# One pass of 24 steps instead of four turns of six in the two edge loops of a graph network kernel

## The chip, the cores and the metric

The kernel runs on one core of a Trainium2 chip. The metric is the device time of one execution in microseconds, as the median of several runs; smaller is better. The engines named here are TensorE (PE for matmuls, PEld for its weight loads), VectorE (DVE), ScalarE (ACT), GpSimd (POOL) and SyncE (SP). Each runs its own stream of instructions and waits for others at semaphores.

## The reference, cut to what matters

The program is two layers of a graph network with a dense stage behind each, on 3125 nodes of 256 features and 50000 edges. The edges come sorted by destination.

```python
edge_index = jnp.stack([src, dst])
x = x + _L0_gnn_ref(_layernorm(x), w, b, edge_index, edge_weight)   # edge phase 0
x = x + _L0_ffn_ref(_layernorm(x)[None], ...)[0]
x = x + _L1_gnn_ref(_layernorm(x), edge_index, w, a_src, a_dst, b)  # edge phase 1
x = x + _L1_ffn_ref(_layernorm(x)[None], ...)[0]
```

Layer 0 gathers for each edge the rows of both its nodes, computes a hyperbolic distance from their dot product and their norms, scales the far row by it and adds the result to the node at the other end (`segment_sum`). Layer 1 is attention with four heads: for each edge a score from two numbers, a running maximum and an exponential by source node, and a weighted sum of the far rows. The dense stages are small mixtures of experts.

## The kernel before, in words

The nodes stand in 25 blocks of 125. A preparation stage sorts the edges into items of 512 edges of one block, and four items (2048 edges, 16 tiles of 128) make one step. There are NH = 31 steps in each of the two edge phases.

In edge phase 0 a step of VectorE (`edges0`) starts with `local_nodes0` for the step after the next (line 1532), then computes a coefficient for each edge of the step in some 40 small operations on 128x16 numbers (lines 1589 to 1641, ScalarE answers one logarithm), builds the weighted one-hot matrix (line 1644), and between these takes the dot products of the next step's tiles (line 1556) and adds finished sums (line 1655). TensorE (`edges0` of its own) multiplies one-hot matrices with node rows (line 740) and with gathered far rows (line 750). ScalarE makes the one-hot matrices two steps ahead. In edge phase 1 a step of VectorE (`edges1`) makes the running maxima (`own_tops`, lines 1662 to 1681; line 1672 runs once in a step), scores and messages (`weigh`), maxima of the next step's tiles (line 1713) and sums (line 1723); TensorE does sums (line 720), scores (lines 780, 821, 825) and transposes, and a few matmuls whose result nobody reads (`keep_busy`, line 788). GpSimd issues the gathers of far rows from DRAM (lines 586 and 610), 16 in a step, two or three steps ahead. SP loads each step's edge list.

The 31 steps of VectorE, TensorE and ScalarE are laid out by `edge_steps`, which each of them calls once in each phase with its own body: step 0 is written out, then a hardware loop (`engine.Fori`) runs TURNS = 4 turns of six written-out steps (1 to 24), then steps 25 to 30 are written out. In the loop the step's number is a register expression, `it * 6 + u`, from which waits and addresses are computed; in a written-out step it is a constant. Six is the smallest number of steps after which all buffer slots repeat. `Count` keeps the totals of two semaphores (`own` and `asked`) through the loop: it is told how many signals one turn makes. The loops of GpSimd (six steps a turn in phase 0, three in phase 1) and of SP (three) are separate.

Of the kernel before, what the change touches and what calls it, by code (L numbers as in the profile page):

```python
# [33 lines left out]
NH = NI // IPH  # L34
# [17 lines left out]
STEPS0, STEPS1, STEPS_X0 = 29, 15, 25  # L52
# [36 lines left out]
        self.base, self.n = self.start, 0  # L89

TURNS = (NH - 4) // 6

def edge_steps(engine, body, *counts):

    body(0, 0, lambda k, by=3: k // by, NH - 1)
    with engine.Fori(0, TURNS) as it:
        for c, per in counts:
            c.enter(it, per)  # L100
        for u in range(1, 7):
            body(it * 6 + u, u % 6, lambda k, by=3, u=u: it * (6 // by) + (u + k) // by, 4)
    for c, per in counts:
        c.leave(TURNS, per)
    for n in range(1 + 6 * TURNS, NH):
        body(n, n % 6, lambda k, by=3, n=n: (n + k) // by, NH - 1 - n)

# [16 lines left out]
def gnn_moe_kernel(nc, x, src, dst, edge_weight, g0_w, g0_b, sW1, sb1, sW2, sb2, sW3, sb3, eW1, eb1, eW2, eb2,  # L125
# [8 lines left out]
    with ctx:  # L134
# [517 lines left out]
        def _(pe):  # L652
# [389 lines left out]
            pe.wait_ge(S["parts_ready"], 1)  # L1042
            near_rows(0, 0, range(T), block_regs(0), first=True)
            edge_steps(pe, edges0)
            for k in (2, 3):
                sums0(NH - 1, NH - 1, k)
# [15 lines left out]
            pe.wait_ge(S["turn1_read"], 8)  # L1062
            scores_by_node(0, 0, range(T))
            edge_steps(pe, edges1)
            for k in range(IPH):
                sums1(NH - 1, NH - 1, k)
# [6 lines left out]
        def _(act):  # L1073
            asked = Count()
# [48 lines left out]
            def near_norms(n, slot, tiles):  # L1123
                for j in tiles:
                    act.wait_ge(S["dot_mm"], n * T + (j + 1))
                    copy(nd[slot % 3][:, j:j + 1], bank[1 + j % 5][:, D:D + 1]).then_inc(S["nd_read"], 1)
# [39 lines left out]
            def own_nodes1(n, slot, first=False):  # L1166

                act.wait_ge(S["local1_ready"], n + 1)
                if first:
                    act.wait_ge(S["table1_written"], 16)  # L1170
                else:
                    act.wait_ge(S["hot1_ready"], n)
                for j in range(T):
                    last = act.activation(distance1[:, j, :], iota_row[:, :], ACT.Abs, scale=-1.0,  # L1174
                                          bias=local1[slot % 3][:, j:j + 1])
                last.then_inc(S["dist_ready"], 1)
                act.wait_ge(S["dist_ready"], n + 1)
                if not first:
                    act.wait_ge(S["sum1_mm"], (n - 1) * IPH)
                act.activation(hot_e[slot % 2], distance1, ACT.Relu, scale=-1.0, bias=1.0).then_inc(S["hot1_ready"], 1)  # L1180
# [76 lines left out]
            near_norms(0, 0, range(5))  # L1257
            serve(lambda: act.activation(ball2[:, 3:4], ball2[:, 1:2], ACT.Tanh))
            near_norms(0, 0, range(5, T))
            edge_steps(act, edges0, (asked, 6))  # L1260
            act.wait_ge(S["zeros_ready"], 1)
            act.dma_start(x_sorted.rearrange("(t p) f -> p t f", p=128), zeros.unsqueeze(1).to_broadcast([128, XT, D + 1]))\
               .then_inc(S["xs_cleared"], 16)
# [22 lines left out]
                for q in range(IPH):  # L1286
                    pens(n, q, 2 + 5 * n + q, (2 + 5 * n + q) % 2)
            own_nodes1(0, 0, first=True)
            edge_steps(act, edges1, (asked, 12))
            for b in range(NB):  # L1290
                act.wait_ge(S["block_turned"], b + 1)
                if b >= 4:
# [20 lines left out]
        def _(dve):  # L1313
            own, asked = Count(), Count()

            def do(ins, meanwhile=None):

                ins.then_inc(S["dve_step"], 1)
                count = own.next()
                if meanwhile:  # L1320
                    meanwhile()
                dve.wait_ge(S["dve_step"], count)
# [222 lines left out]
            def item_regs(which, n, items=range(IPH)):  # L1545
                quad = dve.value_load(item_quad[which][0:1, bass.ds(n, 1)], min_val=0, max_val=(NB - 1) * (PACK ** 4 - 1) // (PACK - 1))
                return [dve.snap(quad // PACK ** k % PACK if k else quad % PACK).with_bounds(min_val=0, max_val=NB - 1)
                        for k in items]
# [178 lines left out]
            def own_rows(n, slot, first=False):  # L1727

                dve.wait_ge(S["turn1_read"], 8 if first else n * TU + 7)
                ts(hot_n[slot % 2], pen[slot % 2], 0.0, None, ALU.is_equal).then_inc(S["own_ready"], 1)  # L1730
# [38 lines left out]
                    ball_of_bias()  # L1769
                dot(0, 0, 0, j)  # L1770
            do(dve.memset(rest, 0.0))
            edge_steps(dve, edges0, (own, 6 * STEPS0), (asked, 6))
            for k, b in zip((2, 3), item_regs(0, NH - 1, (2, 3))):
                add_sums0(NH - 1, k, b)
            dve.wait_ge(S["sum_read"], NI + 2)
# [167 lines left out]
            hn, k, rn, un, f = sc[2][:, :], sc[3][:, :], sc[4][:, :], sc[5][:, :], sc[7][:, :]  # L1943
# [134 lines left out]
            far_parts(0, 0, 0)  # L2078
            tops(0, 0, range(T))
            own_rows(0, 0, first=True)  # L2080
            edge_steps(dve, edges1, (own, 6 * STEPS1), (asked, 12))
            for k, b in enumerate(item_regs(1, NH - 1)):
                add_sums1(NH - 1, NH - 1, k, b)
            dve.wait_ge(S["sum1_read"], NH * IPH + 2)
# [108 lines left out]
```

## Time and profile before

| | us |
|---|---|
| median of 3 runs | 2523.57 (2523.51 to 2526.68) |
| the profiled execution | 2520.98 |
| its span, first to last instruction | 2519.2 |
| steps 1 to 24 of edge phase 0 | 159.75 to 688.16 |
| steps 1 to 24 of edge phase 1 | 1551.52 to 2148.85 |

Times in rows are microseconds from the first instruction. "x8" is a count. In a list of waits, "A L1 <- B L2: 8.4, 3, 3.0" says that engine A stood idle before its instructions of line 1 until B's line 2 was done, 8.4 us in total, 3 times, 3.0 at the longest; "issue" in the place of B means that the engine waited for nothing that the profile shows. A "q" behind an engine's name marks its sequencer, which branches and computes registers and is not counted as busy. PEclk is TensorE's granted clock as a share of 2.4 GHz: 1.00 or 0.50, and between them where a stretch holds both.

### The profile page before, as it was taken

The page shows a single profiled execution, that of the slowest core. Times are in us where ns is not written, and L with a number is a line of the kernel's source. Part 1 is how long each engine was busy: PE and PEld are TensorE (multiplying, and loading weights), DVE is VectorE, ACT ScalarE, POOL GpSimd, SP SyncE. Part 2 cuts the span into 40 slices and gives each one's busy share as a digit, 9 for nine tenths or more (in the row PEclk, how much of TensorE's full clock was granted, in tenths as well). Part 3 has the DMA queues.
Part 4 walks back from the last instruction along what each step waited for, and adds up shares of the span by engine and source line. Part 5 has one row for each costly group of instructions (what it writes and reads, how often), then busy time and mean ns, then how long its engine had stood idle before and what let it go on. Part 6 is the DMA issues. An engine that isn't in the chain of part 4 may idle for free. (4 is left out here: it accounts for less than half of the span.)

```text
span 2519.2 us, 42149 instructions
## 1 busy us (share of the span) xinstructions
PE 1698.9 (67%) x9654; PEld 1218.5 (48%) x9655; DVE 1721.4 (68%) x6178; ACT 1106.3 (44%) x3557; POOL 1647.6 (65%) x1505
## 2 busy tenths in 40 slices
PE   2568777778867214048986518888888888885288
PEld 1246555656645113026554406656666666653255
DVE  7887787777866776962224428878878788778442
ACT  2344454544542111212120007777878788763132
POOL 0366676776766888887777866656666667540467
PEclk7777887888877657569786758999999999997695
DMA  4233333333499600000010133333333335873262
GB/s 115 78 98 98 96 100 98 98 100 90 99 79 80 120 2 2 2 2 3 2 3 3 16 92 92 98 82 92 94 90 88 89 94 90 82 75 72 90 134 45
DMA packets 161629, 181.62 MB, mean 72 GB/s; under 512 B 91513, under 2 KB 128795, under 8 KB 161414
## 3 DMA queue, kind: packets, MB, share of 16 engines
q0 software_dynamic: 71680, 141.24, 29.9%
q1 hardware_dynamic: 76290, 24.12, 4.3%
q10 hardware_dynamic: 13444, 13.96, 2.2%
q8 instruction: 68, 1.11, 0.2%
q14 instruction: 147, 1.20, 0.2%
HBM read 153.32 MB, written 28.92 MB: 72 GB/s over the span
## 5 line engine op out<-in xcount | busy, mean ns | idle before, releaser
L586 POOL DMA_INDIRECT work<-table_gnn,small x496 | 489.9, 988 | 311.8 <-issue 260.2
L569 POOL DMA_INDIRECT edges_by_src<-stage_pay,stage_pos x400 | 538.4, 1346 | 122.8 <-issue 117.0
L1713 DVE TENSOR_REDUCE work<-bank 125x4 f32<-125x512 f32 x496 | 305.6, 679 | 72.4 <-PE bank L825 72.1
L750 PE MATMUL bank<-work 128*125 128x257 f32 x992 | 285.8, 444 | 37.8 <-DVE work L1644 37.8
L740 PE MATMUL bank<-acc_all,work 125*128 x992 | 210.5, 311 | 145.4 <-DVE small L1556 145.0
L610 POOL DMA_INDIRECT rows<-table_gnn,work x176 | 174.8, 993 | 127.0 <-PE bank L720 61.0
L750 PEld LDWEIGHTS bank<-work 128*125 128x125 f32 x992 | 211.6, 222 | 81.1 <-DVE work L1644 44.1
L1084 ACT ACTIVATE work<-bank 125x1024 bf16<-125x1024 bf16 (+4 forms) x179 | 103.0, 586 | 312.6 <-PE bank L870 151.1
L821 PE MATMUL bank<-work,ident_n 125*125 125x512 bf16 x496 | 207.5, 418 | 36.8 <-DVE work L1713 36.8
L1556 DVE CUSTOM_DVE_ANT_0 bank<-work,bank 128x256 f32<-128x256 f32 x496 | 200.8, 448 | 46.0 <-DMA work<-table_gnn,small 36.7
L610 POOL DMA_INDIRECT tmp_all<-table_gnn,work x160 | 161.6, 1010 | 84.8 <-issue 50.6
L825 PEld LDWEIGHTS bank<-work,w_l 96*125 96x125 bf16 x1984 | 195.4, 141 | 44.3 <-issue 3.7
L610 POOL DMA_INDIRECT work<-table_gnn,work x160 | 159.7, 998 | 75.3 <-issue 42.4
L740 PEld LDWEIGHTS bank<-acc_all,work 125*128 125x128 bf16 x992 | 95.0, 105 | 225.5 <-DVE small L1556 155.5
L825 PE MATMUL bank<-work,w_l 96*125 96x128 bf16 x1984 | 200.4, 224 | 0.0
L870 PE MATMUL bank<-ident,work 125*128 125x125 f32 x150 | 23.4, 314 | 246.3 <-issue 121.7
L1111 ACT ACTIVATE work<-iota_row,small 128x125 bf16<-128x125 f32 x496 | 149.7, 390 | 63.9 <-DVE small L1532 63.9
L1084 ACT ACTIVATE small<-bank 128x1 f32<-128x1 f32 x496 | 68.3, 169 | 225.6 <-PE bank L740 225.4
L740 PE MATMUL bank<-tmp_all,work 125*128 x496 | 154.6, 312 | 0.0
L1174 ACT ACTIVATE rows<-iota_row,work 128x125 f32<-128x125 f32 x496 | 146.7, 392 | 0.0
L870 PEld LDWEIGHTS bank<-ident,work 125*128 125x128 f32 x150 | 19.7, 163 | 251.1 <-issue 122.1
L923 PE MATMUL bank<-work,w_l 128*128 128x375 f32 (+1 forms) x360 | 112.6, 471 | 15.6 <-ACT work L1225 15.6
(494 smaller groups left out, 3884.3 us busy)
## 6 DMA issues: line engine op xcount, KB each, us to landing
work<-table_gnn,small POOLq DMA_INDIRECT x496
x_by_expert<-work ACTq DMA_DIRECT2D x1, 7196.0 KB, 35.2
tmp_all<-x_by_expert SPq DMA_DIRECT2D x14, 514.0 KB, 4.8
edges_by_src<-stage_pay,stage_pos POOLq DMA_INDIRECT x400, 2.6
table_gnn<-rows ACTq DMA_DIRECT2D x1, 3295.9 KB
table_gnn<-rows ACTq DMA_DIRECT2D x1, 3137.2 KB
x_rows<-in_x_dram SPq DMA_DIRECT2D x1, 3125.0 KB
out_dram<-x_rows SPq DMA_DIRECT2D x1, 3125.0 KB
```

Of the source, the lines that this page charges most:

```text
L569: pool.indirect_dma_start(out=buckets[which], out_offset=bass.IndirectOffsetOnAxis(ap=stage_pos[par][:, c:c + 1], axis=0), in_=stage_pay[p ...
L586: pool.indirect_dma_start(out=far0[slot % 2][:, j, 0:S0], out_offset=None, in_=table0, in_offset=bass.IndirectOffsetOnAxis(ap=ebuf0[slot % ...
L610: pool.indirect_dma_start(out=far1[slot][:, j, :], out_offset=None, in_=table1, in_offset=bass.IndirectOffsetOnAxis(ap=ebuf[slot].bitcast( ...
L740: mm = pe.matmul(bank[1 + j % 5][:, 0:S0], hot_n0[slot % 2][:, j * 128:(j + 1) * 128], parts0[q][:, bass.ds(blocks[j // SUB] * SP, S0)], s ...
L750: mm = pe.matmul(bank[6 + k % 2][0:BN, 0:S0], hot_w[:, j, :], far0[slot % 2][:, j, 0:S0], start=(jj == 0), stop=(jj == SUB - 1))
L821: pe.matmul(to.rearrange("p (h e) -> p h e", h=H), ident_n[:, :], pen[slot % 2][:, j * 128:(j + 1) * 128].unsqueeze(1).to_broadcast([BN, H ...
L825: mm = pe.matmul(to[:, h * 128:(h + 1) * 128], sel_head[:, j % (T // 2) * H + h, 0:BN], ad_T[slot % 2][:, j // (T // 2) * 128:(j // (T // ...
L1084: return act.activation(to, of, ACT.Copy)
L1111: last = act.activation(distance0[:, j, :], iota_row[:, :], ACT.Abs, bias=local0[slot % 3][:, half * HALF + j:half * HALF + j + 1])
L1174: last = act.activation(distance1[:, j, :], iota_row[:, :], ACT.Abs, scale=-1.0, bias=local1[slot % 3][:, j:j + 1])
L1556: dve.tensor_tensor_reduce(out=near, in0=far0[slot % 2][:, j, 0:D], in1=near, scale=1.0, scalar=0.0, op0=ALU.mult, op1=ALU.add, accum_out= ...
L1713: dve.tensor_reduce(tile_max[slot % 2][:, j, :], bank[(slot * T + j) % 3][0:BN, :].rearrange("p (h e) -> p h e", h=H), AX.X, ALU.max).then ...
```

## The change

`edge_steps` writes out 24 steps in the loop's body instead of six, so that the loop runs one turn instead of four. `Count` is told the signals of a turn of 24 steps. The buffer slots stay those of `u % 6`. Steps 0 and 25 to 30 are written out as before, and the loops of GpSimd and SP stay as they are.

```diff
-TURNS = (NH - 4) // 6
+UNROLL = 24
+TURNS = (NH - 4) // UNROLL
...
-        for u in range(1, 7):
-            body(it * 6 + u, u % 6, lambda k, by=3, u=u: it * (6 // by) + (u + k) // by, 4)
+        for u in range(1, UNROLL + 1):
+            body(it * UNROLL + u, u % 6, lambda k, by=3, u=u: it * (UNROLL // by) + (u + k) // by, 4)
     for c, per in counts:
         c.leave(TURNS, per)
-    for n in range(1 + 6 * TURNS, NH):
+    for n in range(1 + UNROLL * TURNS, NH):
         body(n, n % 6, lambda k, by=3, n=n: (n + k) // by, NH - 1 - n)
...
-            edge_steps(act, edges0, (asked, 6))
+            edge_steps(act, edges0, (asked, UNROLL))
...
-            edge_steps(act, edges1, (asked, 12))
+            edge_steps(act, edges1, (asked, 2 * UNROLL))
...
-            edge_steps(dve, edges0, (own, 6 * STEPS0), (asked, 6))
+            edge_steps(dve, edges0, (own, UNROLL * STEPS0), (asked, UNROLL))
...
-            edge_steps(dve, edges1, (own, 6 * STEPS1), (asked, 12))
+            edge_steps(dve, edges1, (own, UNROLL * STEPS1), (asked, 2 * UNROLL))
```

## Rows read from the trace of the kernel before

**Rows 1.** the page's line of busy time, share of the span and instructions

```profile
PE 1698.9 (67%) x9654; PEld 1218.5 (48%) x9655; DVE 1721.4 (68%) x6178; ACT 1106.3 (44%) x3557; POOL 1647.6 (65%) x1505
```

**Rows 2.** waits of the written-out steps, edge phase 0, 688 to 830 us

```profile
DVE bank L1556 <- DMA work<-table_gnn,small: 34.3, 11, 6.5
```

**Rows 3.** branches of line 98, ns min/median/max, first and last start

```profile
L98 PEldq COMPARE_BRANCH  x8: 79/243/3443, 287.4 to 2143.3; - x8
...
L98 DVEq COMPARE_BRANCH  x8: 55/66/73, 288.8 to 2144.1; - x8
```

**Rows 4.** waits in the loop of edge phase 0, 159.5 to 689 us

```profile
DVE small L1532 <- issue: 8.4, 3, 3.0
```

**Rows 5.** timeline of VectorE, phase 0: start us, us [idle before]

```profile
159.75 0.29 DVE L1589 TENSOR_SCALAR small<-small 128x16 f32<-128x16 f32 x1
...
292.24 0.18 DVE L1532 TENSOR_TENSOR small<-item_base,small 128x16 f32<-128x16 f32 x1 [2.73 <-issue]
...
292.38 0.18 DVE L1589 TENSOR_SCALAR small<-small 128x16 f32<-128x16 f32 x1
...
424.66 0.17 DVE L1589 TENSOR_SCALAR small<-small 128x16 f32<-128x16 f32 x1
...
557.54 0.17 DVE L1589 TENSOR_SCALAR small<-small 128x16 f32<-128x16 f32 x1
...
688.16 0.17 DVE L1589 TENSOR_SCALAR small<-small 128x16 f32<-128x16 f32 x1
```

**Rows 6.** waits in the loop of edge phase 1, 1551 to 2149 us

```profile
PE bank L720 <- issue: 15.1, 6, 3.3
...
DVE work L1540 <- issue: 7.4, 3, 2.6
```

**Rows 7.** timeline of VectorE, starts of steps 1, 4, 6, 9 to 24

```profile
1551.52 0.17 DVE L1672 TENSOR_TENSOR work<-work 125x16 f32<-125x16 f32 x1
...
1622.40 0.23 DVE L1672 TENSOR_TENSOR work<-work 125x16 f32<-125x16 f32 x1
...
1674.46 0.17 DVE L1672 TENSOR_TENSOR work<-work 125x16 f32<-125x16 f32 x1
...
1753.04 0.23 DVE L1672 TENSOR_TENSOR work<-work 125x16 f32<-125x16 f32 x1
...
1824.37 0.24 DVE L1672 TENSOR_TENSOR work<-work 125x16 f32<-125x16 f32 x1
...
1903.18 0.18 DVE L1672 TENSOR_TENSOR work<-work 125x16 f32<-125x16 f32 x1
...
1974.27 0.23 DVE L1672 TENSOR_TENSOR work<-work 125x16 f32<-125x16 f32 x1
...
2053.28 0.24 DVE L1672 TENSOR_TENSOR work<-work 125x16 f32<-125x16 f32 x1
...
2124.63 0.23 DVE L1672 TENSOR_TENSOR work<-work 125x16 f32<-125x16 f32 x1
```

**Rows 8.** stretches of phase 1: us, busy by engine, PEclk, DMA

```profile
1625.40:1632.30 6.90, 6.61 (x21) 4.75 (x22) 3.86 (x11) 5.46 (x22) 5.00 (x5) 0.51 0.40 98
...
1693.70:1697.10 3.40, 0.58 (x3) 0.48 (x3) 1.36 (x3) 3.29 (x9) 0.00 (x0) 1.00 0.09 26
...
1697.10:1704.00 6.90, 4.98 (x13) 3.33 (x12) 3.52 (x24) 1.38 (x3) 0.96 (x1) 0.51 0.02 6
...
1731.30:1734.70 3.40, 3.40 (x11) 2.56 (x9) 3.09 (x8) 2.65 (x11) 2.78 (x3) 0.50 0.46 114
...
1734.70:1847.30 112.60, 94.95 (x724) 69.76 (x723) 94.49 (x285) 92.54 (x313) 73.21 (x73) 1.00 0.36 92
```

**Rows 9.** TensorE's code queue, 160 to 292 us: packets, MB, share

```profile
q8 instruction: 6, 0.10, 0.3%
```

**Rows 10.** timeline of VectorE, L1602 in steps 8 and 25 of phase 0

```profile
316.38 0.18 DVE L1602 TENSOR_TENSOR small<-small 128x16 f32<-128x16 f32 x1 [1.12 <-issue]
...
690.93 0.24 DVE L1602 TENSOR_TENSOR small<-small 128x16 f32<-128x16 f32 x1 [1.01 <-issue]
```

## Prediction

> **What bounds the kernel now.** I read the views in the order from wide to narrow. The busy line of the page [rows 1] names no single bound: VectorE is busy 68% of the span, TensorE 67%, GpSimd 65%. So the question goes to the stretches that the change touches: the 24 loop steps of edge phase 0, of some 528 us and those of edge phase 1, of some 597. The chain of waits that the page follows back from the last instruction covers only the closing expert stage, so I read the list of waits for each loop instead.
>
> In phase 0 a step is a string of small dependent VectorE operations followed by dots and additions; in phase 1 a step goes back and forth between VectorE and TensorE. In neither does a DMA set the pace inside the loop. The steps after the loop are another matter: from step 25 of phase 0 on VectorE waits 34.3 us for gathers [rows 2], but those steps are written out before the change and after it.
>
> Next I looked at the loop's own instructions, which the profile puts on line 98 [rows 3]. Each engine closes a turn with one compare-and-branch; 8 of them per engine, of which 6 jump back and 2 fall through. On VectorE the branch itself takes 0.07 us. On TensorE it takes 0.24 us at the median and up to 3.44 us. That short branch isn't the whole of it on VectorE: the list of waits in phase 0's loop has a group of three, "L1532 waits for issue", 8.4 us together and up to 3.0 us [rows 4]. L1532 is the first operation of a step, three is the number of jumps back, and one of them stands at 292.24 with 2.73 us of idle time [rows 5]. The engine waits for nothing that the profile shows. In phase 1 the same three show as 7.4 us on VectorE's L1540, and TensorE's L720, its first work in a step, has six such waits of 15.1 us [rows 6]. I read these as code that has to be fetched again after a jump back. The fall through at the end of the fourth turn has none of it.
>
> **The change part by part.** It removes three of four passes through the loop's end on three engines in each phase: 18 taken branches, with what follows them. It adds no arithmetic, no DMA, no wait and no semaphore; steps 1 to 24 issue what they did, in the same order, and each queue (SP's loads in turns of three, GpSimd's gathers) has its own loop, which isn't touched. What grows is the code.
>
> *Phase 0.* Two ways to cost the three ends. By the idle rows: 8.4 us [rows 4]. By turns: the starts of steps 1, 7, 13, 19 and 25 [rows 5] give turns of 132.6, 132.3, 132.9 and 130.6 us, 528.4 in all. The first three end in a jump, the fourth doesn't: 2.0 + 1.7 + 2.3 = 5.9 us. The idle rows say more because part of the stall is made up in the step behind it (sums and gathers that arrive meanwhile). I take the middle, 7.2 us, and keep 5.9 and 8.4 as ends.
>
> *Phase 1.* The steps are even here, so a direct count works, on the starts of VectorE's L1672, one per step [rows 7]. Undisturbed steps: 1 to 4 take 70.9 us, 9 to 12 71.3, 15 to 18 71.1, 21 to 24 71.4, so 12 steps make 284.7 us, 23.72 each. The three steps that begin with a jump's step (6 to 9, 12 to 15, 18 to 21) take 78.6, 78.8 and 79.0 us: 236.4 where nine clean steps would be 213.5. So an end costs 7.6 us, more than its stall of some 3.3 us, and three cost 22.9 us. The clock tells the rest [rows 8]. In the stretch from 1693.7, in which TensorE has only 0.58 of 3.4 us of work, the grant is still 1.00 (2.4 GHz); in the 6.9 us behind it it is 0.51 (1.2 GHz); and at 1731.3, a step later, it falls once more to 0.50 for 3.4 us. From 1734.7 to the next end it is 1.00. The stall thus buys two slow pieces, and these go with it.
>
> Not all of that stays won. In the first turn the clock was also at 0.51 from 1625.4 [rows 8], with no branch near: steps 4 and 5 took 52.1 us together [rows 7], 4.6 us above two clean ones. So the loop has such a pair of slow steps by itself. In later turns none shows within the four clean steps before the jump cuts them off. Without jumps, a run of clean steps can reach its own pair: the first came after three clean steps, no run longer than about four is on record, so I expect a period of six or seven steps, and two more pairs in steps 6 to 24. That gives back 9.2 us and leaves 13.7. Ends: none more (22.9), four more (4.4).
>
> A rule of the Trainium skill speaks against all this. Rows first: a branch of 0.07 us on VectorE with 2.73 us of idle time behind it [rows 3, 5]. "Advanced Engine Details and Errata", section Control Flow Timing, gives about 108 ns for a compare-and-branch; an estimate from that page for the six ends is 0.6 us, no measurable change. It prices the instruction alone; the trace disagrees on TensorE, where one branch took 3.44 us [rows 3].
>
> *The longer code.* TensorE's six-step body of phase 0 stays in its buffer now: 6 instruction packets of 16 KB land from 160 to 292 us, while the first turn runs [rows 9], and the same list for 292 to 688 us has none. With 24 steps it must be fetched four times over, 18 packets more. What would a packet cost? The first turn, with its 6 packets, took 132.6 us, the second, with none, 132.3 [rows 5]: 0.3 us for 6, so about 1 us for 18 from above. Nothing from below, since code in sequence arrives ahead of its use. VectorE and ScalarE fetch their code anew in each turn already. I take 0.
>
> *Registers.* The steps still count from a loop register, so waits and addresses are computed as before: nothing. Should a loop of one pass be turned into constants, the nearest rows are L1602's idle time in a loop step, 1.12 us, and in the written-out step 25, 1.01 [rows 10]: 0.11 us, 2.6 us over 24 steps, 5.3 over both phases. I take 0 and keep 5.3 for the lower end.
>
> *Between and behind.* What lies between the phases starts behind phase 0's last sums and gathers, so it moves as a whole; so do the tails, which wait for gathers that are issued earlier by as much.
>
> Sum: 7.2 + 13.7 = 20.9 us. The profiled execution took 2520.98 us (span 2519.2 and 1.8 us around it), the median of the runs is 2523.57, 0.1% above it; I subtract from the median: 2502.7 us.
>
> **The rivals.**
> *The clock stays up* (2493.5): the jump's stall sets up all later slow pairs and the first turn's is a start-up effect. Then 7.2 + 22.9 = 30.1 us. For it: 112.6 us in one piece at 1.00 [rows 8]. Against it: the pair of steps 4 and 5. The Trainium skill's "TensorE: Matmul & The Clock Gate", section Why this matters for your kernels, would side with this rival: it asks only that long idle gaps between matmuls be avoided, and the jump's is the one long gap. The first turn's fall came without one.
>
> *The clock falls more often* (2512.0): four pairs give back 18.5 us, leaving 4.4 + 7.2 = 11.6 us.
>
> *Constants* (2497.4): 5.3 us on top of the forecast.
>
> *The change does nothing* (2523.6, within 0.2%, which is 5 us and about what a measurement of this kernel can tell from no change): what goes is the branch of 0.07 us, and the idle time behind it was cover for something due anyway, a gather or a load, so that a wait for that takes its place. The Control Flow Timing section comes to this time. Against it: turn four of phase 0, without a jump at its end, is the shortest [rows 5].
>
> *Slower* (2562): each further code packet stalls TensorE in phase 0 as a jump does in phase 1, some 3.3 us. 18 packets cost 59 us, less the 20.9 gained: 38 us slower. It decides from 1.2 us a packet on. Against it: the 0.3 us for six above.
>
> **How the numbers follow.** Forecast 0.46, clock stays up 0.20, clock falls more often 0.15, constants 0.08, nothing 0.06, slower 0.05. The first four all end below 2518.5: faster 0.89, same 0.06, slower 0.05. The time is the forecast's, 2502.7. The range goes from all gains with constants (8.4 + 22.9 + 5.3 = 36.6 us: 2487, where I stop at 2488, as the extremes won't meet) to the least of both phases (5.9 + 4.4 = 10.3 us: 2513), which leaves out the last two.
>
> **What would show it.** The new profile should have one compare-and-branch of line 98 per engine and phase, all short; no "waits for issue" of 2 to 3 us on L1532, L1540 or L720; about 18 more packets on the code queue q8; phase 0's 24 steps in some 521 us; phase 1's from step 1 to step 24 in some 559, with the clock at 0.5 in two or three further places and steps of about 27 and 25 us there, all others at 23.7. The prediction is wrong if the issue waits come back at block ends of the straight code, if slow pairs come every third step, or if the stage between the phases lengthens by what phase 0 won.

## The result, and the profile after

The changed kernel takes 2481.40 us (median of 4 runs, 2476.00 to 2491.18) against 2523.54 for the kernel before in the same comparison: ratio 0.9844, 95% interval 0.9821 to 0.9866. It is faster, by 42 us, twice the 20.9 us forecast, and 6.6 us below the range's lower end; the four runs before reach from 2511.76 to 2526.68. The profiled execution took 2485.31 us, 35.7 less than the one before. In the code after, edge_steps' loop is line 99, and the lines behind it are one higher than before: L1602 is L1603, L1672 is L1673.

The page's line of busy time answers to [rows 1], its two code queues follow:

```profile
PE 1695.5 (68%) x9654; PEld 1221.8 (49%) x9654; DVE 1714.9 (69%) x6177; ACT 1103.8 (44%) x3557; POOL 1661.5 (67%) x1505
...
q8 instruction: 75, 1.23, 0.2%
q14 instruction: 101, 0.83, 0.1%
```

No engine does less work by the counts, and its busy time differs by 3 to 14 us either way: the 42 us are idle time for the most part. What did shrink is the sequencers' work: the page counts 42149 instructions before and 38271 after, and nearly all of the difference are instructions that aren't counted as busy. The branches of the loop (duration ns min/median/max, first and last start), for [rows 3]:

```profile
L99 PEldq COMPARE_BRANCH  x2: 67/83/99, 660.5 to 2107.7; - x2
L99 DVEq ALU_OP  x2: 40/40/40, 661.9 to 2108.3; - x2
L99 DVEq COMPARE_BRANCH  x2: 55/55/55, 662.0 to 2108.3; - x2
```

One branch per engine and phase, all short, as foreseen. In the list of waits the issue groups of [rows 4] and [rows 6] (L1533, L1541 and L721 now) are gone. So the stalls were removed; the question is where twice the time came from.

The two loops as windows, each from the start of step 1 to that of step 25 (us, busy by engine, PEclk, DMA share, GB/s). Some windows here and below are set up to 2 us ahead of these starts at both ends; by the starts themselves phase 1 before takes 597.3 us. First before:

```profile
159.75:688.16 528.41, 413.99 (x2306) 312.37 (x2305) 418.40 (x2233) 264.40 (x889) 370.76 (x385) 0.82 0.38 98
1549.50:2146.90 597.40, 510.25 (x3720) 371.69 (x3719) 494.76 (x1562) 461.84 (x1560) 385.64 (x384) 0.97 0.37 91
```

Then after:

```profile
158.90:662.80 503.90, 406.44 (x2306) 311.09 (x2305) 417.94 (x2233) 262.17 (x889) 375.03 (x386) 0.83 0.40 103
1524.80:2113.30 588.50, 515.43 (x3723) 376.27 (x3721) 489.46 (x1561) 465.22 (x1562) 393.07 (x384) 0.96 0.37 92
```

Phase 0 is 24.5 us shorter where 7.2 were forecast; phase 1 only 8.9 shorter where 13.7 were. Together 33.4 of this execution's 35.7 us. (A second profile of the same kernel, e5 below, has 20.4 and 19.9 in the two loops, 40.3 together, nearer to the 42 of the medians.) Phase 0 gives more than any stall that I had found in it, and phase 1 less, at a mean clock of 0.96 in place of 0.97: in this execution TensorE spent 51 us of the loop at 1.2 GHz, against 41 before. In e5's it was 27 us, so this part varies from one execution to the next.

VectorE's waits in phase 0 show what went (us in total, times, longest). The kernel before, with [rows 4] as the fourth group of this list:

```profile
DVE rows L1655 <- PE bank L750: 41.7, 45, 1.7
DVE small L1602 <- issue: 28.1, 24, 1.5
DVE rows L1655 <- DVE small L1609: 8.8, 24, 0.4
...
DVE bank L1556 <- issue: 2.4, 8, 0.4
```

The kernel after:

```profile
DVE rows L1656 <- PE bank L751: 34.2, 46, 1.6
DVE small L1603 <- issue: 24.1, 24, 1.0
DVE rows L1656 <- DVE small L1610: 6.3, 24, 0.3
```

Besides the 8.4 us at the jumps, 7.5 + 4.0 + 2.5 + 2.4 = 16.4 us have gone from four groups that don't stand at the jumps; the first three occur in every step. The largest of them, the wait for TensorE (L750), varies by itself: it is 42.0 us in a second profile of the kernel before (e12), and 37.2 and 36.5 us in e4 and e10, whose phase 0 is the same code. The other three don't vary so. What became shorter in every step is the work of the sequencer between the operations. In the kernel before, each waited-for count and each buffer's address was computed from the loop's register. Two of the lines that did so, by source line, in phase 0's loop (instructions that aren't counted as busy):

```profile
L1322 DVEq ALU_OP  x692: 40/40/45, 160.1 to 678.0; - x173
...
L1554 DVEq ALU_OP  x384: 40/40/47, 166.2 to 687.1; - x192
```

L1322 is the wait inside the helper that chains dependent operations; after the change neither line has an ALU_OP left. A loop that runs once has only one value of its counter, and the waits came out as constants. Counted over the loop of phase 0, VectorE ran 1445 register instructions before (77.6 us of its sequencer) and 145 after (23.6 us); in phase 1's loop 1729 and 721.

### The profile page after: what moved, and what is told of

Its sections match the earlier page's. It is cut to its first block and busy times, and to the rows that moved or that the text cites. A ratio compares the mean times of both kernels' runs of the same rounds, so it can differ in the third digit from the quotient of the medians.

```text
span 2483.3 us, 38271 instructions
## 1 busy us (share of the span) xinstructions
PE 1695.5 (68%) x9654; PEld 1221.8 (49%) x9654; DVE 1714.9 (69%) x6177; ACT 1103.8 (44%) x3557; POOL 1661.5 (67%) x1505
## 3 DMA queue, kind: packets, MB, share of 16 engines
q0 software_dynamic: 71680, 141.24, 29.7%
## 5 line engine op out<-in xcount | busy, mean ns | idle before, releaser
L751 PE MATMUL bank<-work 128*125 128x257 f32 x992 | 282.9, 441 | 34.9 <-DVE work L1645 34.9
L1557 DVE CUSTOM_DVE_ANT_0 bank<-work,bank 128x256 f32<-128x256 f32 x496 | 198.9, 446 | 42.3 <-DMA work<-table_gnn,small 35.6
L924 PE MATMUL bank<-work,w_l 128*128 128x375 f32 (+1 forms) x360 | 115.8, 482 | 13.9 <-ACT work L1226 13.9
```

What stands on the lines that cost most here:

```text
L751: mm = pe.matmul(bank[6 + k % 2][0:BN, 0:S0], hot_w[:, j, :], far0[slot % 2][:, j, 0:S0], start=(jj == 0), stop=(jj == SUB - 1))
L1557: dve.tensor_tensor_reduce(out=near, in0=far0[slot % 2][:, j, 0:D], in1=near, scale=1.0, scalar=0.0, op0=ALU.mult, op1=ALU.add, accum_out= ...
```

## The experiments

Theory A: two gains, no stall after a jump, and constants in place of computed waits and addresses. Theory B: constants are worth nothing, as I had predicted, and the rest is the clock. Theory C (after the first four runs): what e1 showed of the clock was one lucky execution. All but the last run are timed; ratios are to the kernel before on the same chip.

**e1: one pass, with the counter kept in a register.** 24 steps per engine without a jump; the loop goes from 0 to 2 in steps of 2, so it runs once, but its counter stays in a register.

```diff
-    with engine.Fori(0, TURNS) as it:
+    with engine.Fori(0, 2, 2) as it:
...
-            body(it * UNROLL + u, u % 6, lambda k, by=3, u=u: it * (UNROLL // by) + (u + k) // by, 4)
+            body(it + u, u % 6, lambda k, by=3, u=u: it + (u + k) // by, 4)
```

> The 24 steps are written out in one pass as in the changed kernel, but the loop's counter stays a register that may be 0 or 1 (it is 0), so that waits and addresses are computed from it as before the change. Theory A (two gains: no code fetch after a jump, and constants in the place of computed waits and addresses): the number of VectorE's register operations stays near that of before, steps 1 to 24 of edge phase 0 take about 521 us (528.4 before, 503.9 changed), the whole 2505 us, within 8. Theory B (constants are worth nothing; the jumps cost more than their idle rows show): phase 0's steps take 504 us, the whole 2481.

2491.24 us, ratio 0.9889 (0.9854 to 0.9924): 27.6 us for the jumps alone, and less time than theory A's 2497 to 2513. The same register instructions as before are there:

```profile
L1323 DVEq ALU_OP  x695: 40/40/45, 160.3 to 668.9; - x174
...
L1555 DVEq ALU_OP  x384: 40/40/40, 166.2 to 677.8; - x192
```

And the windows of the two loops:

```profile
159.80:678.80 519.00, 411.38 (x2305) 312.45 (x2304) 416.93 (x2234) 264.94 (x889) 374.14 (x384) 0.82 0.38 100
1544.30:2118.80 574.50, 495.96 (x3721) 362.24 (x3719) 494.35 (x1560) 462.66 (x1560) 385.40 (x384) 1.00 0.38 94
```

Phase 0: 528.4 to 519.0 for the jumps (9.4 us), and from there to 503.9 in the changed kernel for the constants (15.1 us), by these three profiles; e12 below says how far they carry. VectorE's waits of phase 0 in e1 agree; of the four groups only the last one shrank by much:

```profile
DVE rows L1656 <- PE bank L751: 41.5, 46, 1.6
DVE small L1603 <- issue: 26.7, 24, 1.5
DVE rows L1656 <- DVE small L1610: 8.6, 24, 0.5
...
DVE bank L1557 <- issue: 0.8, 3, 0.3
```

Phase 1: 597.4 to 574.5, 22.9 us, with the clock up almost throughout. That is the forecast for the jumps to the tenth, but by luck: the nine steps at the jumps, 236.4 us before by [rows 7], took 215.5 here, 20.9 less. Steps 4 and 5 took 3.7 us less, as their slow pair didn't come, and steps 1 to 3 took 1.6 more, for the one fall of the clock.

**e2: four turns of six, with a hint for the branch.** The kernel before; its loop gives the engine a hint about the jump back.

```diff
-    with engine.Fori(0, TURNS) as it:
+    with engine.bass.Fori(0, TURNS, engines=bass.OrderedEngineSet([engine.engine]), hint_back_edge=True) as it:
```

 Theory A: the waits for issue at the head of a turn get shorter or go, registers stay, phase 0's steps take about 521 us and the whole about 2505 us, as with 24 steps and registers. Theory B: 2481 us. Should the hint not reach far enough, 2523 us as before, with the waits in their places.

2509.19 us, ratio 0.9958 (0.9941 to 0.9975). VectorE's idle before L1532 and L1540 shrank from 8.4 and 7.4 us to 0.4 and 0.6, while TensorE's L720 kept 10.2 of 15.1 us. Phase 0's loop took 515.7 us. Phase 1's took 588.4 by the first operations of a step (L1664), but 596.2 by L1672, for behind the loop's end, in step 25, VectorE stands still where it doesn't in the kernel before:

```profile
2135.52 0.16 DVE L1670 TENSOR_TENSOR top<-top,work 125x4 f32 x1 [7.72 <-issue]
```

In step 25 of phase 0 TensorE's weight load at L740 has such a stop of 6.1 us. So the idle time belongs to the jump back and not to the work behind it, which is the same. With the hint it goes on VectorE at the jumps, but a longer stop comes once in each phase where the loop is left. Part of the jumps' gain comes without longer code; the constants' share doesn't: the registers are all there. Both theories' totals (2505 and 2481 us) were missed.

**e3 and e4: one phase at a time.** The changed kernel, with edge_steps in one pass for phase 0 only (e3) or phase 1 only (e4) on all three engines, the other phase in four turns. For e3:

```diff
-            edge_steps(pe, edges1)
+            edge_steps(pe, edges1, unroll=6)
...
-            edge_steps(act, edges1, (asked, 2 * UNROLL))
+            edge_steps(act, edges1, (asked, 2 * 6), unroll=6)
...
-            edge_steps(dve, edges1, (own, UNROLL * STEPS1), (asked, 2 * UNROLL))
+            edge_steps(dve, edges1, (own, 6 * STEPS1), (asked, 2 * 6), unroll=6)
```

> The change in edge phase 0 alone; phase 1 runs four turns of six as before. Both theories: phase 0's 24 steps take 504 us as in the changed kernel, phase 1's take 597 as before, the whole is 24 to 26 us under before, some 2499 us. The forecast on record would give 2516.

> The change in edge phase 1 alone. Theory A: phase 1's 24 steps take 585 to 592 us (597.3 before), as the jumps' 22.9 us and the constants' some 6 us are won and five or six pairs of slow steps with the clock at 0.5 take most of it back; the whole is 8 to 16 us under before, some 2511 us. If the clock stays up, 570 us and 2497.

e3: 2505.11 us, ratio 0.9931 (0.9909 to 0.9953); its phase 0 took 505.6 us, its phase 1 602.1. e4: 2502.89 us, ratio 0.9945 (0.9919 to 0.9971); 519.8 and 574.9. Each phase gains by itself. Phase 0's loop was as expected in e3, the whole wasn't (2499); e4's phase 1 had seven falls of the clock and ended between the two expectations (585 to 592, and 570 with the clock up). By the medians the two make 13.7 + 15.9 = 29.7 us, less than the 42 of both. Part of it is that the untouched phase varies from execution to execution (602.1 against 597.4 in phase 1; e4's runs reach from 2490 to 2516 us); whether anything more is in it wasn't settled.

**e5: the changed kernel again,** for its spread and beside e6 to e8.

> The changed kernel once more, beside the runs of this call. Both theories: the time is 2476 to 2491 us; phase 0's 24 steps take 502 to 506 us; in phase 1 the pieces at half clock come in other numbers and places, so that its 24 steps can take anything from 570 to 592 us (588.4 in the first profile).

2479.47 us, ratio 0.9835 (0.9807 to 0.9862). Its loops:

```profile
160.20:668.20 508.00, 409.48 (x2306) 313.51 (x2305) 419.16 (x2233) 262.19 (x889) 373.48 (x385) 0.83 0.39 102
1533.80:2111.30 577.50, 504.37 (x3723) 369.62 (x3721) 489.55 (x1560) 464.33 (x1562) 393.19 (x384) 0.98 0.38 94
```

Phase 1 is 11 us shorter than in the first profile of the same code, with seven falls of the clock for eleven: from one execution to the next that phase's length goes with the clock. Phase 0's 508.0 us are above the expected 506.

**e6: more filler for TensorE.** The changed kernel with 14 in place of 8 of the matmuls that keep_busy issues in each step of phase 1, whose result nobody reads.

```diff
-WARM, WARM_ROUTER, BUSY = 16, 18, 8
+WARM, WARM_ROUTER, BUSY = 16, 18, 14
```

> The changed kernel with 14 instead of 8 of the matmuls whose result nobody reads (line 789) in each step of phase 1; six more take some 1.3 us at the full clock, and TensorE has 1.7 us of idle time there. Theory A (the clock falls in phase 1 for lack of work around that wait, and steps without it take 23.5 us): hardly a piece at half clock is left, phase 1's 24 steps take 565 us, the whole some 2460. Theory B (the slow pairs have another cause, the clock follows them): the falls stay, and the further matmuls cost up to 1.3 us a step, 2480 to 2515 us.

2467.17 us, ratio 0.9770 (0.9746 to 0.9794): the fastest of all, 12.3 us below e5 and 7 above theory A's 2460. Its runs lie within 7 us of each other, e5's within 15. Phase 1's loop:

```profile
1530.90:2095.50 564.60, 520.22 (x3865) 375.16 (x3864) 489.46 (x1560) 462.69 (x1560) 393.27 (x384) 1.00 0.39 95
```

Not one fall; 24 steps of 23.53 us on average. Set against this loop, half clock costs the changed kernel's 588.5 us 23.9 us, and e5's 577.5 us 12.9. The filler closes TensorE's wait for VectorE at L781. In the changed kernel:

```profile
PE bank L781 <- DVE work L1682: 31.1, 24, 1.7
```

In e6:

```profile
PE bank L781 <- DVE work L1682: 2.5, 6, 0.4
```

**e7: constants in phase 0, registers in phase 1,** one pass in both.

```diff
-            edge_steps(pe, edges1)
+            edge_steps(pe, edges1, known=False)
```

(and the same for ScalarE and VectorE, where known=False takes e1's loop).

> Phase 0 as in the changed kernel; in phase 1 the 24 steps are in one pass too, but with the counter a register, as in the run with registers in both phases. Theory A: phase 0 takes 504 us; phase 1 has steps of 23.9 us, and if it is their length that keeps the clock up, as that profile had it (574.6 us, one fall), the whole is 2470 us, faster than the changed kernel. Theory C (that profile was a lucky one): phase 1 falls as often as in the changed kernel and takes some 597 us, the whole 2490.

2488.11 us, ratio 0.9858 (0.9835 to 0.9882): not better than the changed kernel (e5), whose interval overlaps with it. Its phase 1 took 575.0 us, with one fall, as e1's did. So e1's profile wasn't a single lucky one, as theory C had it. But theory A's 2470 us was missed too, and the profiled execution (2481.15 us, mean granted clock 0.807) is the fastest of six: four of the others have a mean clock of 0.801 or 0.802 and take up to 11 us longer. How often the clock fell in those isn't shown; that registers keep it up in every execution isn't either. The step with registers is longer, 23.88 us where the clock is up, against 23.53 with constants.

**e8: VectorE alone in one pass, with constants;** TensorE and ScalarE keep four turns of six.

```diff
-            edge_steps(pe, edges0)
+            edge_steps(pe, edges0, unroll=6)
...
+            edge_steps(dve, edges0, (own, 24 * STEPS0), (asked, 24), unroll=24)
```

> VectorE alone runs the 24 steps in one pass with constants in both phases; TensorE and ScalarE keep four turns of six. Theory A (VectorE's chain bounds phase 0, the constants shorten it): phase 0 takes 504 to 508 us, as with the whole change. In phase 1 TensorE's stalls of 3.3 us at its jumps stay and with them the slow pieces: 590 to 597 us. The whole 2490 to 2500. If ScalarE's and TensorE's jumps count in phase 0 as VectorE's do, phase 0 takes some 512 us and the whole 2500 to 2508.

2499.81 us, ratio 0.9912 (0.9883 to 0.9941). Phase 0's loop took 511.9 us, the second expectation's 512: VectorE's part alone brings 16.5 of the 24.5 us. Its wait for TensorE is still 41.0 us there, as in the kernel before, while VectorE's other waits are as short as in the changed kernel. Phase 1's loop took 601.5, no less than before, but that says little of the other four runs: the profiled execution, 2516.55 us, is the slowest of the five, and its loop has 61 us at 1.2 GHz against 41 before. At the three jumps VectorE no longer stands still by itself, it waits for TensorE, which still jumps:

```profile
DVE work L1699 <- PE bank L782: 11.6, 3, 4.3
DVE acc_all L1725 <- PE bank L722: 8.9, 3, 3.5
```

**e9: e1 with 14 filler matmuls.** Constants against registers (e6 against e9), with the clock out of the way.

```diff
-WARM, WARM_ROUTER, BUSY = 16, 18, 8
+WARM, WARM_ROUTER, BUSY = 16, 18, 14
```

> 24 steps in one pass with the counter kept in a register (as in e1) and 14 filler matmuls per step of phase 1 (as in e6). Beside e6 it differs only by constants against registers, with the clock out of the way in phase 1. Theory A (constants have a price of their own, about 0.6 us a step in phase 0 and 0.35 us a step in phase 1): phase 0's 24 steps 516 to 522 us (e6: 502.0), phase 1's 24 steps at 23.88 us each, 573 us (e6: 564.7), time 2487 to 2493 us, ratio about 0.986. Theory B (constants are worth nothing and e6's gain is the clock's alone): 2467 us as e6, ratio 0.977, phase 0 near 504 us.

2487.22 us, ratio 0.9860 (0.9843 to 0.9876): in theory A's range, and 0.0090 above e6's ratio, some 23 us (the two ran on different chips). Its loops:

```profile
159.60:678.10 518.50, 410.28 (x2306) 310.44 (x2305) 417.45 (x2234) 264.79 (x889) 375.06 (x385) 0.83 0.38 100
1541.00:2116.00 575.00, 526.21 (x3866) 376.64 (x3865) 495.13 (x1561) 464.39 (x1564) 385.74 (x384) 1.00 0.38 94
```

Constants are worth 518.5 - 502.0 = 16.5 us in phase 0 and 575.0 - 564.6 = 10.4 us in phase 1, of which some 1.6 us go with the one fall of the clock that e9 has there and e6 hasn't. Theory B falls: the intervals of the two ratios lie apart. The constants also make the code shorter (in phase 0's loop the second code queue, q14, took 42 packets in e1 and 29 in the changed kernel), and no run parts the shorter code from the saved instructions.

**e10: the kernel before with 14 filler matmuls.** The diff is e9's, on the kernel before.

> The kernel before (four turns of six, register counters) with 14 filler matmuls per step of phase 1 in place of 8. Theory A: the falls of the clock that do not stand behind a jump go (the two slow steps at 1620 to 1672 us in the profile before, 4 us), those behind the jumps, where TensorE's own sequencer stands still for 3.3 us, may stay: phase 1's 24 steps 586 to 594 us (597.4), phase 0 unchanged, ratio 0.995 to 0.999. Rival theory (the clock is the larger part of the change's gain, and the jumps matter because they cost clock): phase 1 near 575 us, ratio about 0.990.

2505.46 us, ratio 0.9929 (0.9910 to 0.9948), between the two expectations. Phase 1's loop took 588.8 us, as theory A had it, but the ratio is better than its 0.995: phase 0, where the filler doesn't run, happened to take 521.0 us in the profile. The filler takes 13.9 us off the kernel before and 12.3 off the changed one (e6 against e5): a gain of its own that adds to the change's, not the way in which the change works.

**e11: TensorE alone in one pass;** VectorE and ScalarE keep four turns.

```diff
-            edge_steps(dve, edges0, (own, UNROLL * STEPS0), (asked, UNROLL))
+            edge_steps(dve, edges0, (own, 6 * STEPS0), (asked, 6), unroll=6)
...
+            edge_steps(pe, edges0, unroll=24)
```

> TensorE alone takes its 24 steps in one pass; VectorE and ScalarE keep four turns of six. Complement of e8. Theory A (VectorE's registers carry phase 0's gain, and a jump costs as long as any one engine of the chain still jumps): phase 0's 24 steps 515 to 528 us as before, phase 1's 24 steps 582 to 592 us (VectorE's idle of 2.4 to 2.6 us and its second part of 1.85 us at each of three jumps stay, TensorE's 3.3 us goes), ratio 0.993 to 0.998. Rival (TensorE's jump is the whole of phase 1's price, the others wait behind it anyway): phase 1 near 576 us, ratio about 0.991.

2530.97 us, ratio 1.0045 (1.0026 to 1.0063): slower, and both expectations missed. Phase 0's loop took 529.5 us, phase 1's 601.0. TensorE's own stall is gone, and it waits instead for VectorE, whose stall is all there:

```profile
PE bank L807 <- DVE work L1542: 7.5, 3, 2.5
...
DVE work L1542 <- issue: 7.2, 3, 2.4
...
DVE work L1664 <- issue: 3.8, 3, 1.3
```

e8 and e11 together: in phase 1 the engines jump at the same time in a step, so that their stalls stand side by side, and to take one away moves the wait to the other, as the rows show. How much of phase 1's 22.9 us a single engine brings isn't shown, as both profiled executions had 10 to 20 us more of half clock than the kernel before. What makes e11 slower than the kernel before isn't settled; its phase 1 has ten falls of the clock for eight.

**e12: the kernel before once more,** for a second profile.

> The kernel before once more, for a second profile. It tells how far phase 0's 24 steps (528.4 us in the first profile, 519.8 us in e4, whose phase 0 is the same code) and the falls of the clock in phase 1 move from one execution to the next. Theory A: phase 0 519 to 529 us with three idles of 2.4 to 3.0 us at VectorE's jumps and never under 515 us; phase 1 594 to 604 us with 7 to 11 falls. Rival (the profile before was an odd one): phase 0 near 506 us.

2525.65 us. Phase 0's loop took 528.2 us, phase 1's 597.8, with eight falls of the clock: within 0.4 us of the first profile. But phase 0 in the same code took 519.8 us in e4 and 521.0 in e10, all three stops in place, so the differences of single profiles above carry some 8 us of chance. What varies most is VectorE's wait for TensorE (L750): 36.5 to 42.0 us in the four profiles with this code (the kernel before, e4, e10, e12). With it taken off, the rest of phase 0 falls into three groups: 482.6 to 486.7 us with the jumps, 477.5 and 479.4 without them (e1 and e9), 469.0 to 471.0 with constants (the changed kernel, e3, e5, e6, e7). By the means of these groups the jumps cost 6.6 us and the registers 8.1 in VectorE's own time. The wait for TensorE, 40.3 us on average in e1 and e9, is 34.9 where all three engines have constants, which is 5.4 us more. For the whole loop, 502.0 to 508.0 us with constants against 519.0 and 518.5 with registers, the constants are worth 10.5 to 17 us.

## Why the prediction was wrong

The direction was right; the size was wrong, and it failed at one step first of all.

- **"Registers. The steps still count from a loop register, so waits and addresses are computed as before: nothing."** This is the step that failed. With one pass the counter has a single value, and the computed waits and addresses became constants. The diff showed it: the loop's bounds are 0 and TURNS, and TURNS becomes (NH - 4) // 24, which is 1 for the 24 steps. The rival that allowed for it was given 0.08 and 5.3 us, from the idle time of one line, L1602 [rows 10]. That line's share measured 2.6 us in phase 0 (26.7 in e1, 24.1 after), about as priced; but three more groups of waits shrank with it, and the whole was 15.1 us in phase 0 (16.5 in e9 against e6, 10.5 to 17 over all profiles) and some 8.4 in phase 1 where the clock is up. By the medians e1 gains 27.6 us and the change 42: the constants are some 14 of the 21 us by which the forecast was short, though e1's interval leaves some 9 us either way. The other 7 are in e1 too, where the jumps' gain came without the clock's part being given back. One line was taken to stand for a chain in which, by the rows of L1322, 29 waits were computed in every step.
- **Phase 0's three jumps, 7.2 us.** About right: 6.6 in VectorE's own time by the groups under e12; single pairs of profiles say 9.4 (e1) and 9.9 (e9), and against e4 and e10 only 1 to 3. That the stall is the jump's own is shown by e1 and e2.
- **Phase 1's three jumps, 22.9 us.** About right: the nine steps at the jumps took 20.9 us less in e1, 21.0 in e7 and 20.6 in e9. That the whole loop came out at 22.9 in e1 is luck, as said there. That TensorE's stall would do by itself was never claimed; e11, without it, wasn't faster.
- **9.2 us given back to the clock by two further pairs of slow steps.** Right in kind; the size varies. With the pair that was there before, the forecast came to three pairs, 13.8 us. Eleven falls in the changed kernel's profile cost 23.9 us, e5's seven 12.9, and it is e5's execution whose time lies at the median. One execution thus missed this term by 10 us, the other hit it. Three stretches of the changed kernel, a fall, the full clock that follows a second one, and the next fall:

```profile
1648.70:1655.50 6.80, 6.79 (x21) 4.86 (x22) 3.68 (x9) 5.54 (x22) 5.58 (x5) 0.50 0.37 91
...
1679.40:1747.60 68.20, 58.95 (x452) 43.22 (x451) 57.31 (x185) 54.95 (x185) 45.72 (x47) 1.00 0.35 93
1747.60:1754.40 6.80, 6.48 (x23) 4.57 (x22) 4.01 (x12) 5.21 (x21) 4.97 (x5) 0.50 0.41 103
```

  1648.7 to 1747.6 are 99 us, four steps of the loop, where I had expected a period of six or seven (in e5 the longest stretches from one fall to the next are five steps); the fall is to 1.2 GHz, and TensorE was busy for 58.95 of the 68.2 us at 2.4 GHz before it. With registers in the loop there was one fall in 24 steps in the profiles of e1 and e7 (and in e9's, with more filler), so the rival "The clock stays up" holds for these executions and not for the kernel as changed. Why steps that are 0.35 us shorter lose the clock more often is open.
- **The longer code at nothing.** Right. TensorE's code queue took 21 packets in phase 0's loop, 6 before: 15 more where 18 were expected. In the whole execution there are only 7 more (75 for 68), as phase 1's loop, where TensorE fetched code in every turn, took 30 for 37; TensorE's list of waits there has no group for issue, and the rival "Slower" is out.
- **Between and behind, nothing.** What lies before, between and behind the two loops gave 35.7 - 33.4 = 2.3 us in the profile.

The sum that the runs give for the profiled execution: 9.4 + 15.1 in phase 0; 22.9 for the jumps, 24 x 0.35 = 8.4 for the constants, less 23.9 - 1.4 = 22.5 more for the clock than e1 paid (574.5 - 24 x 23.88 = 1.4), in phase 1; 2.3 elsewhere. That makes 35.6 of 35.7 us. It closes because its terms are differences of the same few windows, and is no check on them.

The Trainium skill's "Runtime: NRT & Kernel Launch", section Instruction fetch mechanics, says that code in sequence is fetched ahead, and that a taken branch to code outside the buffered pages stalls until it is fetched. The trace agrees with both halves: the idle groups of 2.4 to 3.3 us go with the branches, and 15 more packets in straight code left no wait for issue on TensorE.

## What to carry to other kernels

When a loop is unrolled to a single pass, look at what its counter was used for: the waits and addresses that were computed from it can turn into constants, and in a chain of small dependent operations (phase 0 here) that can be worth more than the branches; over both phases the branches were the larger part, some 28 of the 42 us. Price such a thing over the whole chain, on each operation that waits, not on the one line whose idle time is seen. Where several engines run the same loop, their stalls can stand side by side, and the wait of one then moves to another unless all of them go; and where a clock that gives way takes back what was won, a few more filler matmuls (here 6 a step, 12.3 us) can be worth adding.

## What the runs showed of the hardware that I had not expected

Register instructions of 40 ns and more on VectorE's sequencer aren't hidden behind the engine's work in a chain: 1307 fewer of them in phase 0's loop (1452 in e1, 145 in the changed kernel, 53.0 us of the sequencer's time) went with a loop that was 10.5 to 17 us shorter, 8.1 of them in VectorE's own time. And the clock fell without any long idle stretch: in the changed kernel's phase 1 TensorE never waited more than 1.7 us by the list, eleven falls all the same; with that one wait filled (31.1 us over the loop to 2.5), there was none. The wait alone doesn't decide it: in e1 it is 32.1 us, and the clock fell once. The Trainium skill's "TensorE: Matmul & The Clock Gate", section Why this matters for your kernels, warns of idle gaps between bursts of matmuls; the cure by filler agrees with it, but the gaps here were shorter than those of the jumps.
